# LoRA weights of the setup built from all ranks at once, products on zeros in between, and small loads on another queue

**Trace summary.** The page is one execution under the profiler, slowest core; times in us unless marked ns, Lnnn a source line. Parts: engine busy times, 40 slices in busy tenths (PEclk is TensorE's granted clock), DMA queues, the critical chain, the costliest instruction groups (busy, mean ns, idle before and its releaser), DMA issues.

```text
span 1505.6 us, 21304 instructions
## 1 busy us (share of the span) xinstructions
PE 1392.1 (92%) x7281; PEld 807.9 (54%) x7281; DVE 793.5 (53%) x2117; ACT 795.1 (53%) x1862; POOL 611.2 (41%) x494
## 2 busy tenths in 40 slices
PE   6999869999999999999999999999999999998885
PEld 4566445565555555555555555555555555544542
DVE  4327664545574556555564548455655554444333
ACT  0112335666566555656566555655655565556640
POOL 1000025553556344634465355634464365523320
PEclk9859979999999999999999999999999999999997
DMA  7012000000000000000000000000000000000000
GB/s 202 4 56 70 1 1 1 1 1 1 1 1 1 13 3 1 1 1 15 1 1 2 14 1 1 1 1 14 2 0 1 8 1 1 1 8 1 1 7 8
DMA packets 20420, 16.95 MB, mean 11 GB/s; under 512 B 5893, under 2 KB 16602, under 8 KB 20186
## 3 DMA queue, kind: packets, MB, share of 16 engines
q1 hardware_dynamic: 20314, 15.59, 3.8%
HBM read 13.49 MB, written 2.10 MB: 10 GB/s over the span
## 4 chain that ended last, share of the span: by engine, by line
PE 64%; DVE 12%; ACT 7%; issue 5%; POOL 1%; DVEq 0%; ACTq 0%; POOLq 0%
PE psum L1522 10%; PE psum L1551 8%; PE psum L1537 8%; PE psum L1343 6%; PE psum L1482 6%; DVE negmax L1114 4%; PE psum L1344 4%; PE psum L1345 4%; ACT arena L822 3%; PE psum L1582 3%; PE psum L1565 3%; PE psum L1573 2%; PE psum L1339 2%; PE psum L1451 2%; PE psum L1452 1%
## 5 line engine op out<-in xcount | busy, mean ns | idle before, releaser
L675 POOL TENSOR_TENSOR arena<-arena,rden 128x1024 f32<-128x1024 f32 (+3 forms) x256 | 323.4, 1274 | 550.6 <-DVE rden L1120 550.5
L822 ACT ACTIVATE arena<-psum,negmax 128x512 f32<-128x512 f32 (+3 forms) x512 | 264.0, 527 | 165.4 <-DVE negmax L1114 154.5
L1114 DVE TENSOR_REDUCE negmax<-psum 128x2 f32<-128x1024 f32 (+3 forms) x256 | 204.9, 821 | 128.8 <-PE psum L1526 127.0
L683 POOL TENSOR_TENSOR tmp_s<-act_t,vg 128x512 f32<-128x512 f32 x112 | 143.2, 1278 | 292.1 <-DVE vg L1080 292.1
L1522 PE MATMUL psum<-ks,qs 64*128 64x512 f32 (+3 forms) x1024 | 199.0, 478 | 14.6 <-ACT arena L822 12.5
L837 ACT ACTIVATE arena<-psum 128x1024 f32<-128x1024 f32 (+3 forms) x256 | 173.3, 707 | 66.1 <-PE psum L1537 66.1
L1551 PE MATMUL psum<-arena 128*64 128x128 f32 (+3 forms) x1024 | 192.6, 457 | 1.1 <-DVE x L1141 0.9
L1537 PE MATMUL psum<-ident,arena 128*128 128x128 f32 x1280 | 176.9, 277 | 6.5 <-ACT arena L802 4.2
L1537 PEld LDWEIGHTS psum<-ident,arena 128*128 128x128 f32 x1280 | 143.3, 140 | 66.3 <-issue 48.1
L1070 DVE SCALAR_TENSOR_TENSOR tmp_u<-psum,cols,gate_b 128x512 f32<-128x512 f32 x128 | 95.8, 748 | 108.9 <-PE psum L1345 106.3
L778 ACT ACTIVATE act_t<-psum,half_b 128x512 f32<-128x512 f32 x128 | 88.2, 689 | 117.5 <-PE psum L1345 117.1
(11 more groups left out here) (230 smaller groups left out, 2183.6 us busy)
## 6 DMA issues: line engine op xcount, KB each, us to landing
x<-in_L_attn_input_seq SPq DMA_DIRECT2D x8, 256.0 KB, 3.0
arena<-in_L_ffn_w_out SPq DMA_DIRECT2D x2, 1024.0 KB, 5.4
out_x<-x SPq DMA_DIRECT2D x8, 256.0 KB, 2.3
arena<-in_L_attn_qkv_w SPq DMA_DIRECT2D x1, 1536.0 KB, 10.6
arena<-in_L_ffn_W SPq DMA_DIRECT2D x1, 1024.0 KB, 6.9
wo<-in_L_attn_out_w SPq DMA_DIRECT2D x1, 512.0 KB, 10.9
act_t<-in_L_wmod SPq DMA_DIRECT2D x1, 384.0 KB, 3.5
vg<-in_L_wmod SPq DMA_DIRECT2D x1, 384.0 KB, 3.1
```

Source lines behind the costliest of these rows:

```text
L675: done("B", "gP", pool.tensor_tensor(p, p, rden[:, j % 2, i, :].unsqueeze(2).broadcast_to([P, 2, (TILES[i] + 1) * P]), ALU.mult))
L683: done("E", "gs", pool.tensor_tensor(tmp_s[:], act_t[:, m % 2, :], vg[:, m % 2, :], ALU.mult))
L822: done("B", "aex", act.activation(tile_prob(i)[:, a], tile_scores(it, i)[:, a], ACT.Exp, bias=negmax[at], accum_out=den[at]))
L1114: done("B", "vnm", dve.reduce_max(negmax[:, j % 2, i, :], tile_scores(it, i), AX_X, negate=True))
```

**Starting point.**

| | before |
|---|---|
| median of 3 runs | 1502.85 us (1501.9 to 1503.28) |
| profiled execution: its time, its span | 1507.49 us, 1505.6 us |
| mean granted TensorE clock | 0.969 |
| busy share: PE, DVE, ACT, POOL | 92%, 53%, 53%, 41% |

**Task.**

```python
E, R, DIM, HID = 8, 16, 128, 256
def _lora_in(xf, W, b, A, B):                     # W (E,HID,DIM), A (E,R,DIM), B (E,HID,R)
    base = einsum('td,ehd->teh', xf, W)
    low = einsum('ter,ehr->teh', einsum('td,erd->ter', xf, A), B)
    return base + low + b
def _lora_out(g, W, b, A, B):                     # W (E,DIM,HID), A (E,R,HID), B (E,DIM,R)
    base = einsum('teh,edh->ted', g, W)
    low = einsum('ter,edr->ted', einsum('teh,erh->ter', g, A), B)
    return base + low + b
h1 = _lora_in(xf, W1, b1, A1, B1);  h3 = _lora_in(xf, W3, b3, A3, B3)
y_e = _lora_out(silu(h1) * h3, W2, b2, A2, B2)
y = einsum('te,ted->td', gates, y_e)              # gates: softmax over experts, best 2 of 8
# around it: mod = silu(c) @ wmod; x += ga * lstm(layernorm(x)*(1+ca)+sa);
#            x += gb * ffn(layernorm(x)*(1+cb)+sb); then a layer of causal attention and experts
```

**Modification.** For w1 and w3, B of all experts (128 columns of expert and rank, two halves of the hidden width) is turned by two transposes, for w2 by one. A is loaded densely as 128 rows of expert and rank. GpSimd multiplies it by a 0/1 column per expert into one masked copy for each expert. The product then runs over all 128 rows with the masked A. Products on a zeroed tile stand at the start and at twelve places of setup. ScalarE's queue issues the first modulation's weights, sixteen small loads and the second modulation's weights. The tables of U, E_FIRST, D_FIRST, F_FIRST and D_EARLY have other places and banks. The core of the diff:

```diff
-U = dict(PE=dict(mod=(12, 30), b1=(14, 16, 18, 20), w1=(22, 22, 26, 32), b3=(40, 42, 44, 47),
-                 w3=(61, 64, 68, 72), b2=(86, 86), w2=(90, 94, 98, 102),
+U = dict(PE=dict(mod=(4, 30), b1=(3,), w1=(11, 15, 17, 21), b3=(24,), w3=(40, 43, 47, 51), b2=(54,),
+                 w2=(61, 66, 68, 73), t=(192, 195, 203, 207, 211, 215, 223, 227),
+                 y=(201, 203, 209, 213, 217, 218, 229, 233), fill=(7, 6, 18, 23, 20, 22, 38, 59, 194, 87, 91, 90)),
...
-D_EARLY = dict(PE=dict(turn1=25, gate=(32, 35, 36, 41), res=55, turn2=64, logit=80, gt=100),
+D_EARLY = dict(PE=dict(turn1=24, gate=(30, 33, 37, 42), res=52, turn2=72, logit=85, gt=125),
...
             sp.dma_start(xs[0][:], x[0].rearrange("(t p) d -> p t d", p=P)).then_inc(x_loaded[0], 16)
-            sp.dma_start(wm[0], wmod0).then_inc(su_wm[0], 16)
-            sp.wait_ge(su_pool, 2)
-
-            def small(dst, src):
-                sp.dma_start(dst, src).then_inc(su_small, 16)
...
+            def lora_job(n, raw, W, Bm, Am):
+                job("w" + n, (raw[:, 0:2048].rearrange("p (m d) -> p m d", m=NM),
+                              W.rearrange("e (c p) d -> p (e c) d", p=P)),
+                    *((raw[:, 2048 + c * P:2048 + (c + 1) * P].rearrange("p (e r) -> p e r", e=NE),
+                       Bm[:, c * P:(c + 1) * P].rearrange("e p r -> p e r")) for c in range(2)))
+                job("a" + n, (dense_a["w" + n], Am.rearrange("e r d -> (e r) d")))
+
+            lora_job("1", raw1, W1, B1, A1)
             sp.dma_start(lstm_w[:], w).then_inc(su_lstm, 16)
             sp.dma_start(lstm_u[:], u).then_inc(su_lstm, 16)
+            lora_job("3", raw3, W3, B3, A3)
...
+            for name in ("w1", "w3", "w2"):
+                pool.wait_ge(su_w["a" + name[1]], 16)
+                for n in range(2):
+                    dst, src = low_a[name][n][:], dense_a[name]
+                    size = [P, 4, src.shape[1]]
+                    pool.tensor_tensor(dst, src.unsqueeze(1).broadcast_to(size),
+                                       of_expert[:, 4 * n:4 * n + 4].unsqueeze(2).broadcast_to(size),
+                                       ALU.mult).then_inc(su_masked, 1)
...
+            act.dma_start(wm[0], wmod0).then_inc(su_wm[0], 16)
+            act.wait_ge(su_pool, 2)
+
+            def small(dst, src):
+                act.dma_start(dst, src).then_inc(su_small, 16)
...
+            act.dma_start(wm[1], wmod1).then_inc(su_wm[1], 16)
             act.wait_ge(su_small, 16 * N_SMALL)
...
+            dve.memset(hBh[:].bitcast(F32), 0.0).then_inc(su_zero, 1)
...
             def u_low_b(it, name, g):
-                raw, n, w = dict(b1=(raw1, 2048, "w1"), b3=(raw3, 2048, "w3"), b2=(raw2, 2048, "w2"))[name] 
+                raw, w = dict(b1=(raw1, "w1"), b3=(raw3, "w3"), b2=(raw2, "w2"))[name]
+                loaded(pe, w, 2 if w == "w2" else 3)
+                dst = claim(it, f"u_{name}{g}")
+                for c in range(1 if w == "w2" else 2):
+                    ins = pe.transpose(dst[:, c * P:(c + 1) * P], raw[:, 2048 + c * P:2048 + (c + 1) * P], ident[:])
+                filled(ins, it, f"u_{name}{g}")
+
+            def u_weights(it, name, g):
                 if g == 0:
-                    loaded(pe, w, 3 if w == "w2" else 4)
+                    pe.wait_ge(set_up["b" + name[1]], 1)
+                    pe.wait_ge(su_masked, dict(w1=2, w3=4, w2=6)[name])
                 dst = claim(it, f"u_{name}{g}")
-                for m in range(4):
-                    at = n + (4 * g + m) * RANK
-                    ins = pe.transpose(dst[0:RANK, m * P:(m + 1) * P], raw[:, at:at + RANK], ident[:])
+                raw = dict(w1=raw1, w3=raw3, w2=raw2)[name]
+                for e in (2 * g, 2 * g + 1):
+                    part, a = dst[:, e % 2 * 2 * P:(e % 2 + 1) * 2 * P], low_a[name][e // 4]
+                    if name != "w2":
+                        pe.matmul(part, a[:, e % 4, :], low_b[name], start=True, stop=False)
+                    for c in range(2):
+                        if name == "w2":
+                            pe.matmul(part[:, c * P:(c + 1) * P], a[:, e % 4, c * P:(c + 1) * P], low_b[name],
+                                      start=True, stop=False)
+                        m = 2 * e + c
+                        ins = pe.matmul(part[:, c * P:(c + 1) * P], raw[:, m * P:(m + 1) * P], ident[:],
+                                        start=False, stop=(name == "w2" or c == 1))
                 filled(ins, it, f"u_{name}{g}")
...
+            def u_fill():
+                for _ in range(2):
+                    pe.matmul(psum[:, U["bank"]["fill"], :], hBh[:, 0:P], hBh[:], start=True, stop=True)
...
+            pe.wait_ge(su_zero, 1)
+            for _ in range(6):
+                u_fill()
             pe.wait_ge(su_pool, 10)
             pe.wait_ge(su_misc, 3)
```

More of the change, by code:

```diff
@@ L117 @@
          bank=dict(turn1=7, gate=(7, 7, 7, 7), res=7, turn2=7, logit=7, gt=7))
-U = dict(PE=dict(mod=(12, 30), b1=(14, 16, 18, 20), w1=(22, 22, 26, 32), b3=(40, 42, 44, 47),
-                 w3=(61, 64, 68, 72), b2=(86, 86), w2=(90, 94, 98, 102),
[L122 to L128, removed]
+U = dict(PE=dict(mod=(4, 30), b1=(3,), w1=(11, 15, 17, 21), b3=(24,), w3=(40, 43, 47, 51), b2=(54,),
+                 w2=(61, 66, 68, 73), t=(192, 195, 203, 207, 211, 215, 223, 227),
+                 y=(201, 203, 209, 213, 217, 218, 229, 233), fill=(7, 6, 18, 23, 20, 22, 38, 59, 194, 87, 91, 90)),
+         ACT=dict(w1=(15, 16, 18, 22), w3=(43, 44, 48, 52), qkv=(113, 131, 136)),
+         DVE=dict(mod=(5, 31), b1=(3,), w1=(13, 17, 19, 30), b3=(29,), w3=(42, 45, 49, 53), b2=(53,),
+                  w2=(62, 67, 69, 75), qkv=(114, 132, 138), t=(196, 198, 204, 208, 212, 216, 224, 225),
+                  y=(214, 242)),
+         bank=dict(mod=(0, 0), b1=(5,), w1=(3, 4, 5, 6), b3=(4,), w3=(3, 4, 5, 6), b2=(1,), w2=(3, 4, 5, 6),
+                   t=(5, 6, 5, 6, 5, 6, 5, 6), y=(4, 4), fill=2))
@@ L129 @@
 TABLES = dict(B=B, C=C, D=D, E=E, F=F, U=U)
 E_FIRST = dict(pitch=5,
-               PE=dict(G=0, h3=2, h1=4, w2=16, turn=107),
-               ACT=dict(G=3, t=5, out=123),
-               DVE=dict(u=4, v=6, res=112, g=10),
+               PE=dict(G=2, h3=1, h1=4, w2=10, turn=109),
+               ACT=dict(G=5, t=5, out=122),
+               DVE=dict(u=4, v=5, res=114, g=7),
                POOL=dict(s=None),
[L137 to L146, removed]
+               bank=dict(h1=(0, 0), h3=(1, 3), G=3, y=2))
+D_FIRST = dict(PE=dict(turn1=23, gate=(34, 42, 45, 48), res=66, turn2=76, logit=82, gt=122),
+               ACT=dict(aff1=21, gate=(43, 44, 48, 52), cell=53, out=60, aff2=75, hi=124, exp=100, gh=123),
+               DVE=dict(ln1=(13, 2), inc=45, cell=49, hid=51, res=65, ln2=(68, 2), lo=120, top=91, gates=113,
+                        glo=118),
+               bank=dict(turn1=7, gate=(7, 7, 7, 5), res=7, turn2=5, logit=3, gt=7))
@@ L147 @@
+F_FIRST = dict(PE=dict(turn=193, V=(195, 206, 208, 208, 211, 214, 214, 224)),
+               ACT=dict(ln=195),
+               DVE=dict(ln=(120, 2), lo=185),
+               bank=dict(V=(5, 5, 1, 6, 5, 6, 5, 6), turn=1))
 B_LAST = dict(pitch=24, o_pitch=24,
@@ L162 @@
               bank=dict(cG=(7, 7), cy=1, res=7, turn=7, logit=7, gt=7, out=7))
-D_EARLY = dict(PE=dict(turn1=25, gate=(32, 35, 36, 41), res=55, turn2=64, logit=80, gt=100),
[L164 to L167, removed]
+D_EARLY = dict(PE=dict(turn1=24, gate=(30, 33, 37, 42), res=52, turn2=72, logit=85, gt=125),
+               ACT=dict(aff1=24, gate=(30, 34, 40, 44), cell=42, out=49, aff2=68, hi=114, exp=93, gh=114),
+               DVE=dict(ln1=(11, 2), inc=29, cell=38, hid=43, res=55, ln2=(56, 2), lo=104, top=74, gates=94,
+                        glo=105),
+               bank=dict(turn1=1, gate=(4, 5, 3, 2), res=7, turn2=7, logit=4, gt=1))
 SINGLE = {("E", -1): E_FIRST, ("D", -1): D_FIRST, ("F", -1): F_FIRST, ("B", 7): B_LAST, ("C", 7): C_NEXT, ("C", 8): C_LAST, ("D", -2): D_EARLY}
@@ L238, in norm_steps @@
     return range(max(k, 0), min(k + per, NORM_STEPS)) if k >= 0 else range(0)
-SETUP = dict(mod=2, b1=4, w1=4, b3=4, w3=4, b2=2, w2=4, t=NE, y=NE)
+SETUP = dict(mod=2, b1=1, w1=4, b3=1, w3=4, b2=1, w2=4, t=NE, y=NE)
 TILES = (3, 2, 1, 0)
@@ L375, in program @@
         raw_c = [arena[:, a:a + 4096] for a in (0, 9984)]
-        low_a1, low_a3 = (tmp_u, tmp_s), [t[:].rearrange("p t d -> p (t d)") for t in xs[2:4]]
-        low_b1, low_b3 = (qs, ks), (xg, gate_b)
+        low_a = dict(w1=[t[:].rearrange("p (e d) -> p e d", e=4) for t in (tmp_u, tmp_s)], w3=xs[2:4],
+                     w2=[raw2[:, 2176 + n * 1024:2176 + (n + 1) * 1024].rearrange("p (e h) -> p e h", e=4)
+                         for n in range(2)])
+        low_b = dict(w1=qs[:, 0, 0:2 * P], w3=qs[:, 0, 2 * P:4 * P], w2=qs[:, 1, 0:P])
+        dense_a = dict(w1=ks[:, 0, 0:P], w3=ks[:, 0, P:2 * P], w2=ks[:, 0, 2 * P:4 * P])
+        of_expert = ks[:, 1, 0:NE]
```

(65 more changed lines are left out.)

**Estimate beforehand.** The prediction took TensorE's stream to bound setup until the first spread of gates, then the LSTM, norm and gates chain. Its sum, 114.6 - 72 = 42 us off with the steady state untouched, gave 1461 us, range 1449 to 1482.

**Outcome.** Faster: a run takes 3.6% less time than it did.

| | before | after |
|---|---|---|
| median | 1503.07 us (4 runs, 1501.9 to 1506.7) | 1448.38 us (4 runs, 1447.21 to 1455.83) |
| ratio to before | | 0.9641, 95% interval 0.961 to 0.9672 |
| profiled execution: its time, its span | 1507.49 us, 1505.6 us | 1449.13 us, 1447.4 us |
| first spread of the gates starts at | 114.6 us | 66.1 us |
| second spread starts at | 194.0 us | 138.0 us |

The kernel is faster by 54.7 us, 3.6%. By the two traces setup is shorter by 48.5 us, the step after it by 7.6 us (79.4 to 71.8) and all the rest by 2.1 us, 58.2 us together. That is 3.5 us more than the medians differ, as the profiled execution of before was 4.4 us above its median and that of after 0.8 us; which stretch had those 4.4 us, its trace alone does not say.

The account below looks back on a forecast made before the run.

Parts of the forecast that it names:

- forecast of 42 us off: Whole kernel: the first spread of gates moves from 114.6 us to 72 us, so 42 us off.
- What bounds it: Setup before the first spread: TensorE ends every wait, from 17.5 us to 114.6 us, idle for about 5 us.
- A block costs 0.72 us with mixed rows at half clock: Setup's weights: 0.72 us for two 128-row instructions and again for two of 16 rows; full rows alone 0.22 us each.
- the weights take 21 us at full clock, 42 us at half: Setup: weights of 24 experts, 69 us before, take 21 us with full rows at full clock, 42 us at half.
- The denser stream and the products on zeros keep the clock up: Setup: both should keep TensorE's clock up; if only it stays at half, spread near 88 us, time 1476 us.
- W1 is issued earlier, weights start near 13 us: Start of setup: W1 issued about 6 us earlier as small loads leave its queue; GpSimd masks A first, weights near 13 us.
- the chain of LSTM, norm and gates: End of setup: this chain, not TensorE, ends the wait; starts about 27 us, parts about 12, 10 and 11.7 us.
- 62 us at best, 72 us with stalls: First spread of gates: 62 us at best, taken as 72 us with in-order stalls and VectorE's copies.
- in-order stalls: Setup's chain: with VectorE's copies, they move the expected spread from 62 us at best to 72 us.
- The steady state is untouched: After setup: no change expected there; the sum holds only setup's 42 us.
- a way to a slower time: First expert stage, VectorE 75 to 85% busy: retimed tables lose setup's gain, products on zeros hinder: 1508 us; slower 0.02.
- low end of 1449 us: Whole kernel: lower bound of the predicted range, 1449 to 1482 us, around 1461 us.

**Why the forecast of 42 us off was right in its mechanism and too small in its size.**

The main cause of the 54.7 us is that TensorE, in setup, no longer alternates between products over 16 rows and over 128. In the kernel before, with each 16-row product replaced by a second 128-row product of as many columns (so the low-rank part is left out) and nothing else changed, the time fell from 1502.96 to 1461.83 us, 41 us. With only the rows put back to sixteen, the changed kernel took 1477.19 instead of 1448.38 us, 29 us more; it has half as many changes of rows in w1 and w3 left to lose. The tables of the step after setup are the second cause: with the old ones put back (and two products on zeros left out) the time was 1457.19 us, 8.8 us more.

The rows act in two ways, on the pace of the products and on TensorE's clock. That the clock comes with the rows is shown by both runs: with full rows in the kernel before it was up at 22.5 us, where it had risen at 52 us by the durations, and with sixteen rows in the changed kernel it was at half from 18 to 40 us and, but for 4 us, from 57 to 90 us; whether it follows the fewer rows, or the pauses in the weight loads at each change of rows, no run separates.

Step by step:

- *What bounds it.* TensorE's stream was said to end every wait in setup until the first experts' stage begins with the spread of the gates, at 114.6 us. Right: with a shorter stream and no other change the spread came at 70.0 us.
- *A block costs 0.72 us with mixed rows at half clock, 0.22 us with full rows at full clock; the weights take 21 us at full clock, 42 us at half.* Right. In the changed kernel, w1's weights took 9.0 us (the first 4 us at half clock), w3's 7.1 us and w2's 7.3 us, about 23 us together, with the other stages' work taken out. Two things lie in the 0.72 us: the half clock, and weight loads that start with their product and not ahead of it. At full clock the same columns (256, in the changed kernel) started 0.63 us apart with sixteen rows against 0.44 us with all. An estimate from the distances of starts in the traces (0.72 and 0.41 us with mixed rows at half and full clock, 0.22 us with full rows at full clock), times 96, gives about 30 us for the clock and 18 us for the pace. The Trainium skill, TensorEngine Tiling (Array Packing), section Key Properties, says that "Changing tiling mode (not just tile) drains the TensorE". The trace agrees if the change between 16 and 128 rows is such a change of mode, which no run here tells: at half clock the weight loads stood idle for 0.65 us ahead of a change to 128 rows and mostly 0.23 us ahead of one to 16, and started with their product; with full rows they started ahead of it.
- *The denser stream and the products on zeros keep the clock up.* Right for the stream: without any product on zeros the clock rose at 20.2 us, 3.5 us into the weights, and the time was 1452.81 us. The products on zeros are worth 4.4 us by the medians, with intervals that overlap. Only 1.4 us of it are in setup, where they keep the clock up through a wait for a norm that is 3.3 us without them. The other 3.1 us by the traces are in the step after, where the clock fell 10 us before the end of the step; with all products on zeros in place and only the small loads on SyncE's queue it fell in that step too, so this part is not shown to be theirs. The twelve at the very start gained nothing that the trace shows: 6.6 us without work follow them and the weights start at half clock. The Trainium skill, TensorE: Matmul & The Clock Gate, section What's actually happening, puts it as "the default state is throttled, and activity releases the throttle". The trace agrees in that the weights alone raised the clock, 3.5 us after they started. But in this case it also fell with TensorE listed as busy without a gap: in the changed kernel with sixteen rows TensorE ran from 51 to 57 us at full clock and then at half.
- *W1 is issued earlier, weights start near 13 us.* W1 was issued at 1.4 us and not at 8.3 us, as said. The start was missed: the weights began at 18.3 us. The small loads, on ScalarE's queue beside W1, landed 3.6 us later than before (the rows were turned at 13.0 instead of 9.4 us), and the first modulation and four products on zeros come ahead. A of w1, which must be masked first, landed only at 13.1 us and was masked at 15.2 us, so 13 us was out of reach. It cost little. With the small loads back on SyncE the weights started at 20.3 us, and the time was 1450.09 us, within the noise of 1448.38 us.
- *Then the chain of LSTM, norm and gates ends the wait, 62 us at best, 72 us with stalls.* The chain was right and the stalls were mis-sized: it began at 32.0 us, not 27, but from there took 15.1 us for the LSTM (12 expected), 8.1 us for the norm (10) and 11.0 us from the second turn to the spread (11.7), 34.1 us against 33.7 us. (27 us and 33.7 us make 60.7 us, and not the 62 us that was put down.) The 10 us added for in-order stalls did not come; the 5 us of later start did. So the spread was at 66.1 us and the term 48.5 us by the traces, less whatever lies in it of the 4.4 us by which the profiled execution of before was above its median, instead of 42 us.
- *The steady state is untouched; that was the whole rest of the sum.* This is the step that failed. The step behind setup, whose tables the diff changes too, went from 79.4 to 71.8 us from spread to spread. About 2 us of that only moved across the mark, as the first experts' products now stand ahead of the spread. With the old tables put back (and the two products on zeros that stand there left out) it took 79.4 us again and the kernel 1457.19 us, 8.8 us more: by the traces 5 us up to the second spread and 3 us behind it. That term was left at zero, and the tables were named only as a way to a slower time; together with the stalls it puts 1448.4 us just under the low end of 1449 us.

**What to carry to other kernels.**

Where short contractions stand between full ones, try padding them to the full 128 rows (masking the operand took GpSimd 1.04 us for 512 columns). In this kernel it cost no columns, let the weight loads run ahead again and gave back the clock. When durations double and the profile shows no gap, look at the rows of the products (16\*128 beside 128\*128 in the timeline) before looking for waits. Price retimed tables in a diff as a term of their own, from the waits of the step that they order. And when a run differs by a few us, look where in the trace they lie before giving them to the edit: most of the 4.4 us of the products on zeros went with a fall of the clock in a later step.

**What the runs showed of the hardware that was not expected.**

- TensorE's clock fell from its full to its half level at 57.5 us in the run with sixteen rows while TensorE had no wait from 51 to 90 us: distances of starts of 0.63 us became 1.15 us. With full rows the clock fell in setup only where TensorE had waited or idled (6.6 us ahead of 13 us; 1.9 us ahead of 61.8 us and 1.0 us ahead of 63.9 us, after which a product that takes 0.39 us at full clock took 0.63 us).
- In the kernel before the granted clock reads 1.00 from the start until about 63.5 us, but a pair of LSTM products took 1.91 us at 49 us and 1.02 us at 54.6 us, close to the ratio of the two levels, 1.2 and 2.4 GHz. In this trace only durations tell the level before the first fall that the clock's reading shows.
- Products on a tile of zeros kept the clock up as other products do: with them between setup's work the first pair of LSTM products after the norm took 1.10 us, without them 2.05 us.
